# Relu squared whole on ScalarE, z rounded on GpSimd, weights and x turned on the host, new slot orders

## What was changed

ScalarE squares all 1,024 columns of the relu and VectorE makes one product with up; ru and GpSimd's multiplication by relu are gone. GpSimd rounds z. The turned z is kept by VectorE for even tiles and by ScalarE for odd ones. x, W, A, Bm and the three weights come from the host already turned, in a few large loads; x and the residual stay in SBUF whole. Each ternary weight is made in two halves: ScalarE sums, scales and rounds the one, VectorE sums and GpSimd scales and rounds the other, VectorE clips both. The first two tiles are projected by W and by the adapter's low-rank pair directly, the others by w_eff as before. The small per-row values are in rings of four, every engine has a new order of steps, and the special order at the end, its extra buffers and the turns that TensorE made for its clock there are gone.

```diff
@@ laid out on the host @@
+def laid_out(inputs):
+    ...
+    x_turned = x.reshape(tiles, rows, d // P, P).transpose(3, 0, 2, 1)
+    cond_wt = np.asarray(inputs["L0_cond_W"]).T.reshape(d // P, P, d).transpose(1, 0, 2)
+    a_cols = a.reshape(P, d).T.reshape(d // P, P, P).transpose(1, 0, 2)
+    return {
+        ...
+        "x_rest": x_turned[:, 2:],
+        "first": np.concatenate([x_turned[:, :2].reshape(P, -1), a_cols.reshape(P, -1),
+                                 np.broadcast_to(scalings, (P, scalings.size))], axis=1),
+        "second": np.concatenate([cond_wt.reshape(P, -1), a.reshape(P, d), b.transpose(0, 2, 1).reshape(P, d)], axis=1),
+        "gate_wt": gate.T.reshape(d // P, P, -1),
+        "up_wt": up.T.reshape(d // P, P, -1),
+        "down_wt": down.T.reshape(2, -1, P, d).transpose(0, 2, 1, 3).reshape(2, P, -1),
+        ...
+    }
...
@@ sync: what is loaded, in what order @@
+            sp.dma_start(first[:], first_in).then_inc(s_first, 16)
+            sp.dma_start(second[:], second_in).then_inc(s_second, 16)
+            load_weights(0, 0, gate_wt)
+            load_weights(0, 1, gate_wt)
+            load_weights(1, 0, up_wt)
+            load_weights(1, 1, up_wt)
+            load_x(0)
+            load_weights(2, 0, down_wt)
+            load_weights(2, 1, down_wt)
+            sp.dma_start(g_all[:], ...)
+            load_x(1)
+            load_residual(0)
+            load_x(2)
+            load_residual(1)
+            load_residual(2)
...
@@ gpsimd @@
-            def times_relu(base, t, j):
-                ...
-                nc.gpsimd.tensor_tensor(prod[j][:, SQ:I], ru[j][:, SQ:I], relu[j][:, SQ:I], ALU.mult).then_inc(s_prodg, 1)
...
+            for n in range(3):
+                scale_weights(n, 1)
+                round_weights(n, 1)
...
+            def round_z(t, j, r):
+                pool.wait_ge(s_zscale, t + 1)
+                if t >= 2:
+                    pool.wait_ge(s_zturn, t - 1)
+                nc.gpsimd.tensor_scalar(z_q[j][:], prod_g[j][:], z_scale[r][:], MAGIC_H, ALU.mult, ALU.add).then_inc(s_zq, 1)
...
+            for n in range(TILES + 2):
+                run(round_z, n - 2)
+                run(norm_root, n - 1)
+                run(times_norm, n)
...
@@ scalar @@
-                columns = squared(base, t)
-                nc.scalar.activation(ru[j][:, 0:columns], relu[j][:, 0:columns], ACT.Square).then_inc(s_rsq, 1)
...
-                nc.scalar.activation(z_q[j][:], prod_g[j][:], ACT.Identity, bias=MAGIC_H,
-                                     scale=z_scale[j][:]).then_inc(s_zq, 1)
...
-                nc.scalar.copy(x_t[j][:].rearrange("p k t -> p (k t)"), x_ps).then_inc(s_xt, 1)
...
+            def square_relu(t, j, r):
+                act.wait_ge(s_relu, t + 1)
+                nc.scalar.activation(square[j][:], relu[j][:], ACT.Square).then_inc(s_square, 1)
+
+            def keep_q2(t, j, r):
+                act.wait_ge(s_zturn, t + 1)
+                nc.scalar.activation(q2_t[j][:], z_ps, ACT.Identity, bias=-HALF_BIAS).then_inc(s_q2, 1)
...
+            keep_xa(0)
+            keep_xa(1)
+            sum_abs(0)
+            run(round_y, 0)
+            run(keep_q1, 0)
             scale_weights(0)
             round_weights(0)
+            sum_abs(1)
+            scale_weights(1)
             round_weights(1)
+            run(round_y, 1)
+            run(relu_gate, 0)
+            run(keep_q1, 1)
+            run(square_relu, 0)
+            sum_abs(2)
+            run(square_of_floor, 0)
+            run(round_y, 2)
             scale_weights(2)
+            run(relu_gate, 1)
             round_weights(2)
+            for n in range(2, TILES + 4):
+                run(keep_q1, n)
+                run(square_relu, n - 1)
+                run(sum_squares, n - 2)
+                run(square_of_floor, n - 1)
+                run(round_y, n + 1)
+                run(relu_gate, n)
+                if n % 2 == 1:
+                    run(keep_q2, n - 4)
...
@@ vector @@
-                nc.vector.tensor_tensor(ru[j][:, SQ:I], relu[j][:, SQ:I], up_ps[:, SQ:I], ALU.mult).then_inc(s_ru, 1)
...
+            def sum_abs(n):
+                dve.wait_ge(s_ffn[n][1], 16)
+                nc.vector.tensor_reduce(abs_sum[:, 2 * n + 1:2 * n + 2], ffn_raw[n][1][:], AX.X, ALU.add, ...)
+            def clip(n, h):
+                dst = (gate_t[h][:], up_t[h][:], down_t[h][:].rearrange("p b o -> p (b o)"))[n]
+                dve.wait_ge(s_rnd[n][h], 1)
+                nc.vector.tensor_scalar(dst, ffn_near[n][h][:], 1.0, -1.0, ALU.min, ALU.max).then_inc(s_clip[n], 1)
+            def product(t, j, r):
+                dve.wait_ge(s_square, t + 1)
+                dve.wait_ge(s_up, t + 1)
+                nc.vector.tensor_tensor(prod[j][:], square[j][:], up_ps[:], ALU.mult).then_inc(s_prod, 1)
...
+            run(largest_y, 0)
+            run(step_y, 0)
+            add_weights(0)
+            run(inverse_step_y, 0)
+            sum_abs(0)
+            add_weights(1)
+            mean(0)
+            add_weights(2)
+            add_weights(3)
+            run(largest_y, 1)
+            run(step_y, 1)
+            run(inverse_step_y, 1)
+            sum_abs(1)
+            clip(0, 0)
+            clip(0, 1)
             mean(1)
+            for n in range(4, 8):
+                add_weights(n)
+            constants()
+            clip(1, 0)
+            clip(1, 1)
+            for n in range(2, TILES + 6):
+                run(largest_y, n)
+                run(step_z, n - 4)
+                run(step_y, n)
+                run(inverse_cube, n - 2)
+                if n == 2:
+                    sum_abs(2)
+                run(inverse_step_y, n)
+                if n == 2:
                     mean(2)
+                    down_constant()
+                run(inverse_step_z, n - 4)
+                run(product, n - 2)
+                if n == 3 or n == 4:
+                    clip(2, n - 3)
+                run(square_of_norm, n - 3)
+                run(scale_out, n - 5)
+                if n % 2 == 1:
+                    run(keep_q2, n - 5)
+                run(largest_z, n - 3)
+                run(finish, n - 6)
+                run(inverse_norm, n - 4)
...
@@ tensor @@
-            def turn_x(base, t, j):
-                ...
-            def turn_ternary(n, ps):
-                ...
-            def turn_down():
-                ...
-            def stay_fast():
-                ...
+            def project_early(t):
+                ...
+                for k in range(KD):
+                    nc.tensor.matmul(y_ps, x_early[:, t, k, :], w_t[:, k * D:(k + 1) * D], start=(k == 0), stop=False)
+                nc.tensor.matmul(y_ps, xa_sb[t][:], b_t, start=False, stop=True).then_inc(s_y, 1)
...
+            times_a(0)
+            times_a(1)
+            project_early(0)
+            for n in range(4):
+                lora(n)
+            ...
+            total(0)
+            run(turn_q1, 0)
+            project_early(1)
+            for n in range(4, 8):
+                lora(n)
+            stay_warm(4)
+            total(1)
+            stay_warm(8)
+            run(gate, 0)
+            run(turn_q1, 1)
+            run(project, 2)
+            run(up, 0)
+            run(gate, 1)
+            total(2)
+            for n in range(3, TILES + 6):
+                run(turn_q1, n - 1)
+                run(project, n)
+                run(up, n - 2)
+                run(gate, n - 1)
+                run(turn_q2, n - 5)
+                run(down, n - 6)
```

More of the change, by code:

```diff
@@ L60, in pair, with part_of @@
             return [sb(f"{name}{n}", shape, dt) for n in range(2)]
+        def part_of(parts, t):
+            return next(n for n, (first, end) in enumerate(parts) if first <= t < end)
         ident = sb("ident", [P, P])
-        ident_b = sb("ident_b", [P, P], BF16)
         ident_h = sb("ident_h", [P, P], F16)
@@ L67, in adapter_ffn @@
         half = sb("half", [P, 1])
[L69 to L75, removed]
+        table_in = sb("table_in", [P, 1])
+        first = sb("first", [P, EARLY * D + D + NA])
+        x_early = first[:, 0:EARLY * D].rearrange("p (t k r) -> p t k r", t=EARLY, k=KD)
+        a_cols = first[:, EARLY * D:EARLY * D + D].rearrange("p (k r) -> p k r", k=KD)
+        s_all = first[:, EARLY * D + D:]
+        second = sb("second", [P, KD * D + 2 * D])
+        w_t = second[:, 0:KD * D]
+        a_rows = second[:, KD * D:KD * D + D]
+        b_t = second[:, KD * D + D:]
+        a_par = sb("a_par", [P, 2, D])
         s_from = sb("s_from", [P, NA])
         s_own = sb("s_own", [P, NA])
+        s_par = sb("s_par", [P, 2])
         w_eff = sb("w_eff", [P, NA, KD * D])
+        xa_sb = [sb(f"xa_sb{n}", [P, P]) for n in range(EARLY)]
         idx_sb = sb("idx_sb", [1, TILES], I32)
[L81 to L85, removed]
+        ffn_raw = [[sb(f"{n}_raw{h}", [P, I]) for h in range(2)] for n in ("gate", "up", "down")]
```

(121 more changed lines are left out.)

667 lines of the change are left out of this document (196 added, 471 removed).

## The computation

```python
y = x @ W.T + s[idx] * ((x @ A[idx].T) @ Bm[idx].T)     # 256 -> 256
gate = aq(y) @ wq(w_gate).T                             # 256 -> 1024
up   = aq(y) @ wq(w_up).T
act  = up * square(relu(gate))
act  = act * rsqrt(mean(square(act)) + 1e-6) * g        # over 1024
out  = x + aq(act) @ wq(w_down).T                       # 1024 -> 256
```

## The kernel as it stood

| what | value |
|---|---|
| median of 3 runs | 108.62 us (108.05 to 110.38) |
| profiled execution, its time and its span | 108.36 us, span 106.6 us |
| busy share of the span: PE, DVE, ACT, POOL | 87%, 83%, 78%, 79% |
| granted TensorE clock | full in every stretch |
| busy in the first 10 us: PE, DVE, ACT, POOL | 7.66, 2.67, 2.26, 4.95 us |
| POOL prod_g (1,024 columns), mean of one | 2370 ns |
| POOL prod (640 columns), mean of one | 1549 ns |
| POOL norm (one column), mean of one | 551 ns |
| POOL scaling or rounding of a weight of 2,048 columns | 1981 and 1901 ns |
| DVE z_max (1,024 columns), mean of one | 1211 ns |
| DVE prod of 384 columns; of 1,024 columns for the last tile | 554 ns; 1.21 us |
| DVE z_q of the last tile; keeping turned z | 0.75 us; 0.68 us |
| ACT relu; squares with the sum, mean of one | 1030 ns; 1066 ns |
| ACT x_t; square of 1,024 columns and turned z kept, both in the last tiles | 360 ns; 1.04 and 1.00 us |
| PE turn of one half of x, two to a tile | 276 ns |
| weights landed after issue: gate, up, down | 6.0, 8.1, 8.6 us |

### Its profile

How to read it: one execution, slowest core, us unless ns; L and a number is a source line. 1 busy time by engine, 2 the same in 40 slices (tenths; PEclk the granted TensorE clock), 3 DMA queues, 4 the chain that set the end, 5 groups by cost and what they waited for, 6 DMA issues and landing times.

```text
span 106.6 us, 2546 instructions
## 1 busy us (share of the span) xinstructions
PE 92.5 (87%) x668; PEld 63.0 (59%) x668; DVE 88.4 (83%) x249; ACT 83.7 (78%) x153; POOL 83.8 (79%) x70
## 2 busy tenths in 40 slices
PE   4978698899977999999989999998999988785890
PEld 4866586656734765656565746555566644564860
DVE  1028379867899999999899999998999999999881
ACT  1323587365999999999999999999999989999600
POOL 3392393897999999999888989897998989968200
PEclk9999999999999999999999999999999999999999
DMA  0899993010231000423324140414132030321112
GB/s 8 161 337 355 391 402 119 6 49 17 82 101 49 3 6 22 125 53 98 100 56 113 35 148 0 151 36 120 47 100 68 31 98 6 101 56 42 49 55 98
DMA packets 11776, 10.39 MB, mean 97 GB/s; under 512 B 3059, under 2 KB 11379, under 8 KB 11763
## 3 DMA queue, kind: packets, MB, share of 16 engines
q1 hardware_dynamic: 11472, 10.10, 30.4%
q10 hardware_dynamic: 290, 0.14, 0.6%
HBM read 8.13 MB, written 2.10 MB: 96 GB/s over the span
## 4 chain that ended last, share of the span: by engine, by line
DVE 39%; issue 23%; PE 15%; ACT 8%; DMA 6%; DVEq 4%; SPq 2%; ACTq 0%
DVE z_max L491 14%; DMA gate_raw<-in_L_ffn_w_gate 6%; DVE y_max L437 4%; DVE o_sb L552 4%; PE y_ps L751 3%; ACT relu L358 3%; DVE o_scale L530 2%; DVE z_scale L506 2%; ACT gate_rounded L301 2%; PE gate_ps L683 2%; DVE prod L477 2%; PE up_ps L726 2%; DVE y_step L444 2%; PE up_ps L683 2%; PE gate_ps L714 2%
## 5 line engine op out<-in xcount | busy, mean ns | idle before, releaser
L264 POOL TENSOR_TENSOR prod_g<-prod,g_all 128x1024 f32<-128x1024 f32 x16 | 37.9, 2370 | 1.7 <-DVE prod L477 1.4
L272 POOL TENSOR_TENSOR prod<-ru,relu 128x640 f32<-128x640 f32 x15 | 23.2, 1549 | 1.0 <-DVE ru L485 0.7
L769 PE MATMUL o_ps<-down_t,q_t 128*128 128x256 bf16 x120 | 15.7, 274 | 4.4 <-DVE q_t L537 3.1
L491 DVE TENSOR_REDUCE z_max<-prod_g 128x1 f32<-128x1024 f32 x16 | 19.4, 1211 | 0.0
L328 ACT ACTIVATE z_q<-prod_g,z_scale 128x1024 f32<-128x1024 f32 x15 | 17.3, 1152 | 1.8 <-DVE z_scale L506 1.8
L726 PE MATMUL up_ps<-up_t,q_t 128*128 128x512 bf16 x64 | 16.4, 378 | 2.0 <-DVE prod L477 1.9
L751 PE MATMUL y_ps<-w_eff,x_t 128*128 x64 | 17.3, 393 | 0.5 <-DVE w_eff L425 0.4
L769 PEld LDWEIGHTS o_ps<-down_t,q_t 128*128 128x128 bf16 x120 | 10.6, 98 | 11.6 <-DVE q_t L537 8.9
L366 ACT ACTIVATE squares<-prod 128x1024 bf16<-128x1024 f32 x16 | 17.1, 1066 | 0.2 <-DVE prod L477 0.2
L358 ACT ACTIVATE relu<-gate_ps 128x1024 f32<-128x1024 f32 x16 | 16.5, 1030 | 0.1
L714 PE MATMUL gate_ps<-gate_t,q_t 128*128 128x512 bf16 x64 | 16.4, 379 | 0.0
(11 more groups left out here) (85 smaller groups left out, 153.4 us busy)
## 6 DMA issues: line engine op xcount, KB each, us to landing
x_in<-in_x SPq DMA_DIRECT2D x16, 128.0 KB, 2.1
out<-o_sb SPq DMA_DIRECT2D x15, 128.0 KB, 1.7
x_res<-in_x SPq DMA_DIRECT2D x14, 128.0 KB, 2.2
gate_raw<-in_L_ffn_w_gate SPq DMA_DIRECT2D x1, 1024.0 KB, 6.0
up_raw<-in_L_ffn_w_up SPq DMA_DIRECT2D x1, 1024.0 KB, 8.1
down_raw<-in_L_ffn_w_down SPq DMA_DIRECT2D x1, 1024.0 KB, 8.6
g_all<-in_L_ffn_subln_weight SPq DMA_DIRECT2D x1, 512.0 KB, 9.4
w_raw<-in_L_cond_W SPq DMA_DIRECT2D x1, 256.0 KB, 4.2
```

Source lines behind the costliest of these rows:

```text
L264: nc.gpsimd.tensor_tensor(prod_g[j][:], prod[j][:], g_all[:], ALU.mult).then_inc(s_pg, 1)
L272: nc.gpsimd.tensor_tensor(prod[j][:, SQ:I], ru[j][:, SQ:I], relu[j][:, SQ:I], ALU.mult).then_inc(s_prodg, 1)
L491: nc.vector.tensor_reduce(z_max[j][:], prod_g[j][:], AX.X, ALU.max, apply_absolute_value=True).then_inc(s_zmax, 1)
L769: last = nc.tensor.matmul(ps, q2_t[j][:, b * P:(b + 1) * P], down_t[:, b, :], start=(b == 0), stop=(b == KI - 1))
```

## Forecast, written ahead of the run

About 4.7 us of work on each of VectorE and ScalarE, plus small gaps, was taken to set the pace. 108.6 - 4 (steady tiles) - 2 (start) + 0.6 (end) = 103.2 us, range 100.0 to 106.8.

## On the chip

Change in run time: -3.6%.

| | before | after |
|---|---|---|
| median | 108.42 us (4 runs) | 104.62 us (4 runs) |
| ratio | | 0.9644, 95% interval 0.9605 to 0.9683 |
| profiled execution, its span | 108.36, 106.6 us | 104.63, 102.9 us |
| first gate matmul starts | 22.04 us | 17.52 us |
| product of tile 0 starts | 24.95 us | 24.07 us |

"Product" is VectorE's multiplication with up, one per tile, so its starts are a clock of the pipeline. Three stretches add up to the change of the span: to tile 4 +0.12, tile 4 to the last -6.41 (51.97 to 45.56), the end +2.59, in sum -3.70 us. From tile 4 to tile 12 a tile took 4.91 us before ((82.23 - 42.98)/8) and 4.25 after. Each kernel has a slower state in which some executions end 1.5 us or more later (110.38 of before, 106.09 of after), and ratios, intervals and the comparisons of spans go by the others.

A forecast was written before the change was run, and what follows sets the result against it.

The forecast's parts named there:

- the steady tiles: Steady state: 4.5 us per tile, 0.4 less; over 15 tiles with a partly filled pipe, about 4 us.
- gaps that do not shrink: Steady tiles: an allowance for small gaps between the engines' work that stay, behind the expected 4.5 us per tile.
- Taking 0.5 us of work off VectorE and ScalarE: Steady tiles: VectorE and ScalarE each have 0.5 us less work, from about 4.7 us each per tile.
- TensorE's turn of x: Steady tiles: TensorE loses two turns of x, about 0.5 us.
- VectorE and ScalarE both bound the steady kernel: Steady state: the pace is about 4.7 us of work on each of the two engines, plus small gaps.
- The start, forecast 2 us earlier: Before tile 0's product: gate starts 5 us earlier, but only 2 us are counted as gain.
- a cost of 3 of the 5 us: Start: weights must still arrive and VectorE and ScalarE do more work on them, so 2 of 5 us count.
- The end, forecast 0.6 us longer: End: it loses its own tail order, which gives 0.6 us back.
- the slower engines of the last tile: Last tile's z: rounded by GpSimd (about 1.0 us instead of 0.75), kept by ScalarE (1.0 instead of 0.68).
- the strongest way to no gain: New slot orders close a loop or delay down's turned z: slots stay 4.9, 108 us; within 2% had 0.11.

## Afterwards

### Why the prediction was right in its sum and wrong in its terms

The forecast was 103.2 us with a range of 100.0 to 106.8, faster; measured were 104.62 against 108.42, ratio 0.9644. The direction, the range and most of the size hold. The terms behind them do not, and they erred in opposite ways: the steady tiles gave 2.4 us more than forecast, the start gave about 2 less and the end cost 2 more. That the sum came out as near as it did is in part luck.

**The main cause of the measured gain is the pace of the steady tiles.** It was forecast 0.4 us less per tile and 4 us in all, and was 0.66 less per tile (4.25 instead of 4.91) and 6.4 in all. The step that failed is "gaps that do not shrink": in the changed kernel the instructions of VectorE and ScalarE follow one another without idle stretches, and VectorE's spacing is tighter. With the new division of the work alone, in the old orders, a tile took 4.76 us and the kernel 110.37 us, slower than before. With x turned on the host besides it took 4.76 again. So the new division without the rest gave 0.15 of the 0.66, and 0.51 came only with what those kernels lacked: the new orders, the rings of four for the small per-row values and the few large loads. It shows on VectorE, where the same twelve instructions need 4.39 us in the old order and 4.01 in the new one, 5.04 and 4.45 in slots that keep a turned z. Which of the three gives it, the order, the fewer waits that rings need or the loads, was not tried apart. Nor were the new orders run with the old division of the work, so the 0.15 and the 0.51 are what each step gave in this sequence, and not the worth of each by itself.

**Taking 0.5 us of work off VectorE and ScalarE was read as 0.4 to 0.5 off the tile.** By the starts of VectorE's instructions the work did fall by 0.37: the multiplication of relu by up (ru) moved the next start by 0.73, the product moves it by 1.14 instead of 0.48, and a turned z by 0.6 in half of the slots, so -0.73 + 0.66 - 0.30. But with ru and the turned z gone the spacing of what is left grew. The result's instruction (o_sb), which waits for four semaphores, had started 0.08 us ahead of ru's recorded end and now started only 0.01 ahead of the end of the short z_step; y_step, with no turned z in between, started 0.03 after the end of the y_max that it needs. ScalarE's 0.36 us copy of x was worth nothing in the old orders, since ScalarE then waited for VectorE; in the changed kernel a copy of that size on ScalarE costs 0.19 us per tile. TensorE's turn of x was priced at 0.5 us, but in the kernel before it moved the next start by 0.22 (65.65 to 65.87).

**That VectorE and ScalarE both bound the steady kernel holds.** In the changed kernel, putting every turned z on VectorE raised the pace from 4.25 to 4.43 and the time to 106.35 us; a small copy more on ScalarE raised it to 4.44, with a time of 106.13 us whose interval takes in that of the changed kernel. TensorE works 9.92 of 10 us there, and whether it is a limit as well was not tried. The Trainium skill, "ScalarE: Activation LUTs", section "What ACT_TABLE_LOAD costs", says that activations back to back overlap by about 93 ns; the trace of the changed kernel is near that, with 0.10 to 0.15 us between nearly all of them. The Trainium skill, "VectorE: DVE Perf Modes", section "Rules for kernel authors", advises for chained operations to minimize their number and not the semaphores; here the number alone does not give the time, as twelve equal operations took 4.39 or 4.01 us, with order and waits both changed.

**The start, forecast 2 us earlier, gave nothing by tile 4.** The first gate matmul did come 4.5 us earlier (forecast: 5). But the first product, whose up was done at 21.94, waited for 24.07 in VectorE's queue behind the absolute sum and the mean of down's weights. ScalarE then kept the turned y of tile 2 only at 27.04, behind down's scaling and rounding; TensorE worked 1.45 of 4 us, and its granted clock was at half from about 29.4 to 36.2 us. The forecast had the extra weight work on both engines as a cost of 3 of the 5 us, and had no term for the clock. Where the clock falls is not explained: in the profiles of the two kernels that only add work to VectorE or to ScalarE it was at half at 20 to 24 us instead, and tile 4 came at 41.87 and 42.19 us where it came at 43.10. With idle turns of TensorE put into the early slots the kernel took 102.96 us, but its profile too has the dip at 21 to 24, and from tile 0 to tile 4 it took as long as those two (16.56 against 16.58 and 16.81 us), so that the turns themselves saved the clock is not shown.

**The end, forecast 0.6 us longer, was 2.6 longer.** The forecast priced the slower engines of the last tile (they cost 0.37 and 0.34 us). It missed that GpSimd now also rounds z of tile 13 in front of the last multiplication (0.97 us), and that one bank and two result buffers make the last two tiles follow each other (0.4 and 0.3 us). With VectorE rounding the last z, a bank and a buffer of their own, the kernel took 103.54 us, though the interval of its ratio touches that of the changed kernel.

The loop of ScalarE, TensorE and VectorE through y (y rounded, turned, projected, its maximum), named as the strongest way to no gain, did not close: VectorE worked 9.99 of 10 us.

### What to carry to other kernels

On an engine that is full, count the times from start to start of its instructions, not their lengths, and look again after taking work out: here 0.37 us less work on VectorE gave 0.15 per tile until orders and waits were changed too, and that gave 0.51 more. A pipeline's start and end deserve their own sum, one engine queue at a time: an instruction that is ready is worth nothing behind one that is not. When a run's start differs from another's by about a microsecond, look at where the granted clock fell before giving the difference to the edit.

### What was not expected of the hardware

- TensorE's granted clock fell to half after a stretch in which it worked 1.45 of 4 us, and stayed there for about 6.8 us although it was then busy without a break from 32 to 36 us. In another kernel it worked 1.35 of 4 us and kept the full clock. In kernels with the same start the dip lay at 20 to 24 or at 29 to 36 us, and in two executions, one with the idle turns and one without them, there was none.
- Where VectorE is full, most instructions start about 0.08 us before the recorded end of the one ahead. Behind a short instruction, one that waits for four semaphores started up to 0.14 us after that end, and one that needs the result just ahead 0.03 after it. Over the twelve instructions of a slot this came to 0.38 us per tile, and to 0.59 in slots that keep a turned z.
